# Lora matrices fetched by slot in order of use, batch 2's y from rounded parts, the mix's low parts on VectorE, gates transposed later

**Trace summary.** One profiled execution on the slowest core, in us unless ns is written; L12 is line 12 of the kernel. 1 busy time (PEld: TensorE's weight loads), 2 busy tenths in 40 slices (PEclk: granted clock), 3 DMA queues, 4 the chain that ended last, 5 costly groups with the idle time before them and its releaser, 6 DMA issues.

```text
span 96.5 us, 1620 instructions
## 1 busy us (share of the span) xinstructions
PE 91.1 (94%) x564; PEld 78.3 (81%) x564; DVE 62.6 (65%) x172; ACT 38.9 (40%) x75; POOL 9.4 (10%) x15
## 2 busy tenths in 40 slices
PE   3999899999999999999999999999999999999960
PEld 2489799984676695699899889989989988999950
DVE  2002429678978791899995988778678754376470
ACT  4002435449496052802940790673277015121010
POOL 0770000000019920000000000000000000000000
PEclk9999999999999999999999999999999999999999
DMA  1999999999999940089966900200020020020006
GB/s 12 306 414 252 399 422 433 420 416 417 401 382 346 402 197 12 0 245 392 301 262 173 375 8 0 109 0 0 0 109 7 0 109 0 0 109 3 0 6 211
DMA packets 4909, 18.45 MB, mean 191 GB/s; under 512 B 676, under 2 KB 932, under 8 KB 3878
## 3 DMA queue, kind: packets, MB, share of 16 engines
q1 hardware_dynamic: 3604, 15.87, 44.3%
q10 hardware_dynamic: 1154, 1.97, 5.5%
q0 software_dynamic: 144, 0.52, 1.3%
HBM read 16.26 MB, written 2.10 MB: 190 GB/s over the span
## 4 chain that ended last, share of the span: by engine, by line
PE 86%; DVE 6%; ACT 4%; issue 1%
PE bank L821 8%; PE bank L823 8%; PE bank L822 8%; PE bank L745 7%; PE bank L695 7%; PE bank L765 5%; PE bank L758 5%; PE bank L678 4%; PE bank L683 4%; PE bank L815 3%; ACT mix1h L363 3%; PE bank L734 3%; DVE mix1l L638 2%; PE bank L761 2%; PE bank L768 2%; PE bank L800 2%
## 5 line engine op out<-in xcount | busy, mean ns | idle before, releaser
L821 PE MATMUL bank<-mix1h,yTh 128*128 128x256 f32 (+1 forms) x52 | 16.3, 313 | 0.0
L823 PE MATMUL bank<-mix1h,yTl 128*128 128x256 f32 (+1 forms) x52 | 16.1, 309 | 0.0
L822 PE MATMUL bank<-mix1l,yTh 128*128 128x256 f32 (+1 forms) x52 | 16.0, 308 | 0.0
L560 DVE TENSOR_TENSOR cond1l<-cond1f,cond1h 128x1024 fp32r<-128x1024 f32 x12 | 14.5, 1222 | 2.2 <-ACT cond1h L343 2.2
L343 ACT CAST cond1h<-cond1f 128x1024 fp32r<-128x1024 f32 x12 | 12.5, 1049 | 0.0
L384 ACT ACTIVATE ex<-lg,top 128x8 f32<-128x8 f32 x8 | 2.4, 302 | 22.4 <-DVE top L496 22.4
L822 PEld LDWEIGHTS bank<-mix1l,yTh 128*128 128x128 f32 x52 | 9.8, 189 | 0.0
L821 PEld LDWEIGHTS bank<-mix1h,yTh 128*128 128x128 f32 x52 | 9.8, 189 | 0.0
L823 PEld LDWEIGHTS bank<-mix1h,yTl 128*128 128x128 f32 x52 | 9.8, 188 | 0.0
L695 PE MATMUL bank<-left,xT 128*128 128x84 f32 x64 | 7.8, 273 | 0.4 <-issue 0.4
L695 PEld LDWEIGHTS bank<-left,xT 128*128 128x128 f32 x64 | 7.5, 192 | 0.5 <-issue 0.5
(11 more groups left out here) (109 smaller groups left out, 181.3 us busy)
## 6 DMA issues: line engine op xcount, KB each, us to landing
cond1f<-cond_dram SPq DMA_DIRECT2D x8, 1024.0 KB, 8.6
xT<-xT_dram SPq DMA_DIRECT2D x4, 512.0 KB, 8.2
xn<-xn_dram SPq DMA_DIRECT2D x4, 512.0 KB, 9.3
out_dram<-out_sb ACTq DMA_DIRECT2D x7, 256.0 KB, 2.0
mix1f<-mix_dram SPq DMA_DIRECT2D x1, 784.0 KB, 13.5
head<-head_dram SPq DMA_DIRECT2D x1, 512.0 KB, 4.6
mix1f<-mix_dram SPq DMA_DIRECT2D x1, 512.0 KB, 14.3
head<-head_dram SPq DMA_DIRECT2D x1, 392.0 KB, 3.8
```

What stands on the lines that cost most here:

```text
L560: TT(cond1l[p][:, ks], cond1f[b % 3][:, ks], cond1h[p][:, ks].bitcast(fp32), ALU.subtract).then_inc(cond1_lo, 1)
L821: mm(ps, yTh[b % 2][:, k], h[:, k], start=k == 0, stop=False, skip_group_check=True)
L822: mm(ps, yTh[b % 2][:, k], l[:, k], start=False, stop=False, skip_group_check=True)
L823: return mm(ps, yTl[b % 2][:, k], h[:, k], start=False, stop=k == K - 1, skip_group_check=True)
```

**Old kernel.**

| what | value |
|---|---|
| time, median of 3 | 99.56 us |
| profiled execution | 98.61 us, span 96.5 us |
| TensorE matmul busy | 91.1 us (94%) |
| VectorE busy | 62.6 us (65%) |
| ScalarE busy | 38.9 us (40%) |
| GpSimd busy | 9.4 us (10%) |
| granted TensorE clock | 1.0 throughout |
| bias product (L860), in the chain that ended last | 0.59 us |
| L291, GpSimd's part of the mix's low parts | 2 x 2,344 ns |

**Reference program.**

```python
# x: (8, 128, 512); A, B of the lora by slot s0[b] of 32; V[s1[b]] of 16 (512 x 512)
def layer0(x):
    c = x @ W.T + b + 2.0 * (x @ A[s0]) @ B[s0]              # lora, rank 16
    logits = c @ Wr.T                                        # 4 experts, best 2, softmax of them
    return sum_e gate_e * (c @ A0[e].T) @ B0[e].T * 4.0      # rank 16
x = x + layer0(x)
def layer1(x):
    y = x @ V[s1].T                                          # one matrix for each batch
    probs = softmax(y @ Wg.T)                                # 8 experts, best 2, renormalized
    return y @ Wb.T + bb + sum_e p_e * (y @ A1[e].T) @ B1[e].T
x = x + layer1(x)
```

**Patch.** The lora's A and B are fetched with one transfer per batch, by a slot number read into a register, in a layout that needs no transpose; before, one gather fetched all of them and TensorE transposed them. The B product is made in two parts (batches 0 and 1; 2 to 7), and the bias is a row of it. y of batch 2 uses rounded parts. The mix's low parts are all made by VectorE. The transposes of the gated products stand later in TensorE's order (`late`). The diff, cut to its core:

```diff
-    PLAIN = (0, 2)
+    PLAIN = (0,)
...
+        lora = sb("lora", [P, NB, 2 * K * R])
...
+        ROWS = (2 * R + 1, NB * R)
+        LB = (0, ROWS[0])
+        loraB = sb("loraB", [P, K, sum(ROWS)])
...
+        def load_lora(eng, b):
+            s = eng.value_load(slots[0:1, b:b + 1], min_val=0, max_val=lora_dram.shape[0] - 1)
+            eng.dma_start(lora[:, b], lora_dram[bass.ds(s, 1)].rearrange("s p n -> p (s n)")
+                          ).then_inc(lora_in[b // 2], 16)
...
+            sp.wait_ge(slots_in, 16)
+            load_lora(sp, 1)
             load_x(0)
             sp.dma_start(up0f[:], up0_dram).then_inc(up0_in, 16)
             load_x(1)
-            sp.dma_start(up1f[:], up1_dram).then_inc(up1_in, 16)
+            load_lora(sp, 6)
+            load_lora(sp, 7)
             load_x(2)
             load_x(3)
-            sp.wait_ge(slots_in, 16)
+            sp.dma_start(up1f[:], up1_dram).then_inc(up1_in, 16)
...
-            pool.wait_ge(idx_ready, 1)
-            nc.gpsimd.indirect_dma_start(lora[:], None, lora_dram, bass.IndirectOffsetOnAxis(ap=idx[:, 0:1], axis=0)
-                                         ).then_inc(lora_in, 16)
+            nc.gpsimd.memset(loraB[:, :, LB[1] + 1:LB[1] + 2 * R], 0.0).then_inc(loraB_pad, 1)
...
-            pool.wait_ge(hw0_ready, 6)
-            for c in range(2):
-                pool.wait_ge(mix1_hi, c + 1)
-                half = slice(c * K // 2 * CA, (c + 1) * K // 2 * CA)
-                TT(mix1l[:, half], mix1f[:, half], mix1h[:, half].bitcast(fp32), ALU.subtract).then_inc(mix1_lo[0], 1)
-            pool.wait_ge(mix1_lo[0], 2)
...
+            for b in (0, 2, 3, 4, 5):
+                load_lora(act, b)
...
+            def left_A(j):
+                act.wait_ge(lora_in[j], 32)
+                for c in range(2):
+                    at = slice(0, R) if c == 0 else slice(R + Q0, 2 * R + Q0)
+                    copy(left[:, :, j, at], lora[:, 2 * j + c, 0:K * R].rearrange("p (k r) -> p k r", k=K)
+                         ).then_inc(leftA_ready[j], 1)
+
+            left_A(0)
             left_fold(0)
-            act.wait_ge(loraAT_done, 1)
-            aT = loraAT_ps[:].rearrange("p (k j c r) -> p k j c r", k=K, j=NP, c=2)
-            copy(left[:, :, :, 0:R], aT[:, :, :, 0]).then_inc(leftA_ready, 1)
-            copy(left[:, :, :, R + Q0:], aT[:, :, :, 1]).then_inc(leftA_ready, 1)
             act.wait_ge(up0_in, 16)
             copy(up0h[:], up0f[:]).then_inc(up0_hi, 1)
+            left_A(1)
             h0_copy(0)
             h0T_copy(0)
-            act.wait_ge(biasq_done, 1)
-            for u, (b0, b1) in enumerate(UNIT):
-                row = BROW[u]
-                act.wait_ge(own_ready, u + 1)
-                copy(own_lora[row:row + 1, b0:b1], biasq_ps[row:row + 1].rearrange("p (a q) -> p a q", a=1)
-                     .to_broadcast([1, b1 - b0, Q0])).then_inc(own_bias, 1)
+            left_A(2)
+            left_A(3)
...
             exp0(0)
+            hw0T_copy(0)
             act.wait_ge(up1_in, 16)
             copy(up1h[:], up1f[:]).then_inc(up1_hi, 1)
-            hw0T_copy(0)
+            act.wait_ge(up0_lo, 1)
+            copy(up0b[0:U0], up0l[0:U0]).then_inc(up0b_lo, 1)
             act.wait_ge(bias1_in, 32)
             copy(up0b[U0:2 * U0], biasf[U0:2 * U0]).then_inc(bias1_hi, 1)
-            act.wait_ge(up0_lo, 1)
-            copy(up0b[0:U0], up0l[0:U0]).then_inc(up0b_lo, 1)
             h0_copy(1)
             cond_hi(1, 0)
+            h0T_copy(1)
             cond_hi(1, 1)
             x_hi(1)
-            h0T_copy(1)
             y_copy(0)
             exp0(1)
+            cond_hi(2, 0)
+            yT_copy(0)
+            cond_hi(2, 1)
+            hw0T_copy(1)
+            hw0T_copy(2)
+            y_copy(1)
             act.wait_ge(mix1_in[0], 16)
             mix_hi(slice(0, K // 2 * CA))
             mix_hi(slice(K // 2 * CA, K * CA))
-            yT_copy(0)
+            x_hi(2)
             act.wait_ge(mix1_in[1], 16)
             mix_hi(slice(K * CA, K * M1))
-            hw0T_copy(1)
-            hw0T_copy(2)
-            y_copy(1)
             exp1(0)
 
             for b in range(1, NB - 2):
-                if b + 2 in ROUND:
-                    x_hi(b + 2)
-                    cond_hi(b + 2, 0)
+                cond_hi(b + 2, 0)
                 hwT_hi(b - 1)
                 yT_hi_copy(b)
-                if b + 2 in ROUND:
-                    cond_hi(b + 2, 1)
+                x_hi(b + 2)
+                cond_hi(b + 2, 1)
                 y_copy(b + 1)
                 exp1(b)
...
+            def lora_B(u):
+                b0, b1 = UNIT[u]
+                for j in range(b0 // 2, b1 // 2):
+                    dve.wait_ge(lora_in[j], 32)
+                at = LB[u] + b0 * R
+                nc.vector.tensor_copy(loraB[:, :, at:at + (b1 - b0) * R].rearrange("p k (b r) -> p k b r", r=R),
+                                      lora[:, b0:b1, K * R:].rearrange("p b (k r) -> p k b r", k=K)
+                                      ).then_inc(loraB_ready[u], 1)
+
+            def own(u):
+                b0, b1 = UNIT[u]
+                n = ROWS[u]
+                dve.wait_ge(loraq_done, u + 1)
+                nc.vector.scalar_tensor_tensor(
+                    own_lora[0:n, b0:b1], loraq_ps[u].rearrange("p (a q) -> p a q", a=1).to_broadcast([n, b1 - b0, Q0]),
+                    LORA_SCALE, mine[0:n, b0:b1].rearrange("p (b a) -> p b a", a=1).to_broadcast([n, b1 - b0, Q0]),
+                    ALU.mult, ALU.mult).then_inc(own_ready, 1)
...
+            lora_B(0)
             left_fold(1)
-            dve.wait_ge(loraBT_done, 1)
...
+            def mix_low(part):
+                cols = slice(0, K * CA) if part == 0 else slice(K * CA, K * M1)
+                dve.wait_ge(mix1_hi, 2 + part)
+                TT(mix1l[:, cols], mix1f[:, cols], mix1h[:, cols].bitcast(fp32), ALU.subtract).then_inc(mix1_lo[part], 1)
+
             route0(0)
-            dve.wait_ge(up1_hi, 1)
-            TT(up1l[:], up1f[:], up1h[:].bitcast(fp32), ALU.subtract).then_inc(up1_lo, 1)
+            lora_B(1)
             hw0T_low(0)
             x1_early(0)
             x1_early(1)
+            own(1)
+            dve.wait_ge(up1_hi, 1)
+            TT(up1l[:], up1f[:], up1h[:].bitcast(fp32), ALU.subtract).then_inc(up1_lo, 1)
...
             route0(1)
-            dve.wait_ge(mix1_hi, 3)
-            tail = slice(K * CA, K * M1)
-            TT(mix1l[:, tail], mix1f[:, tail], mix1h[:, tail].bitcast(fp32), ALU.subtract).then_inc(mix1_lo[1], 1)
+            cond_lo(2, 0)
             hw0T_low(1)
             hw0T_low(2)
+            cond_lo(2, 1)
             x1_pair(1)
+            x_lo(2)
             route1(0)
+            mix_low(0)
 
             for b in range(1, NB - 2):
-                if b > 1 and b + 2 in ROUND:
+                if b > 1:
                     cond_lo(b + 2, 0)
                 hwT_lo(b - 1)
                 yT_low(b)
                 if b == 1:
                     x1_pair(2)
-                    if b + 2 in ROUND:
-                        cond_lo(b + 2, 0)
-                if b + 2 in ROUND:
-                    cond_lo(b + 2, 1)
-                    x_lo(b + 2)
+                    mix_low(1)
+                    cond_lo(b + 2, 0)
+                cond_lo(b + 2, 1)
+                x_lo(b + 2)
+                if b == 1:
+                    route1(b)
                 finish(b - 1)
-                route1(b)
+                if b > 1:
+                    route1(b)
                 if b < 3:
                     x1_half(3, b - 1)
...
+            def lora_product(u):
+                pe.wait_ge(loraB_ready[0], 2)
+                if u:
+                    pe.wait_ge(loraB_ready[1], 1)
+                    pe.wait_ge(loraB_pad, 1)
+                    pe.wait_ge(left_rest[0], 1)
+                for k in range(K):
+                    last = mm(loraq_ps[u], loraB[:, k, LB[u]:LB[u] + ROWS[u]], probe0[:, k], start=k == 0, stop=k == K - 1)
+                last.then_inc(loraq_done, 1)
...
+            def y_product(b, amid=(), late=()):
                 n = NTH[b]
                 p = n % 2
+                if b >= 2:
+                    pe.wait_ge(y_ready, b)
+                pe.wait_ge(x1_hi, n + 1)
+                pe.wait_ge(cond1_hi, 2 * n + 2)
+                for k in range(K):
+                    mm(y_ps[b][:], x1h[p][:, k], cond1h[p][:, k], start=k == 0, stop=False)
+                pe.wait_ge(cond1_lo, 2 * n + 1)
+                for k in range(K // 2):
+                    mm(y_ps[b][:], x1h[p][:, k], cond1l[p][:, k], start=False, stop=False)
+                for step, of in amid:
+                    step(of)
+                pe.wait_ge(x1_lo, n + 1)
+                for k in range(K):
+                    mm(y_ps[b][:], x1l[p][:, k], cond1h[p][:, k], start=False, stop=False)
+                for step, of in late:
+                    step(of)
```

(145 more changed lines are left out.)

1 line of the change is left out of this document (removed).

**Predicted.** TensorE was taken to bound the kernel from the fold to the end, unless another engine comes last. Mix of batch 1 1.1 us late, less 0.7 us gained ahead, gave plus 0.4 us; predicted 99.8 us, range 98.2 to 101.3 us.

**After the run.** Run time went up by 3.7%.

The changed kernel takes 102.64 us (median of 5 executions, 102.44 to 103.85); the kernel before, run beside it, takes 99.38 us (98.61 to 99.68). The ratio is 1.0369, with a 95% interval of 1.0322 to 1.0416: slower by 3.7%, where 99.8 us was forecast. The profiled execution is the longest of the five, with the lowest granted clock (0.983 on the mean, 0.993 to 0.998 in the others), so its rows show the clock's part larger than the median has it; the profile before is that of its shortest execution (98.61 us), so differences between the two traces are larger than between the medians.

What follows compares the result with a forecast made beforehand.

Steps and rivals of the forecast that it cites:

- later low-rank wait: On TensorE in the batches behind the mix of batch 1: hardly more than the 0.4 us already lost.
- What bounds the stretch: From the fold to the end, TensorE's instructions follow one another, so work taken from it counts unless another engine comes last.
- its last low part: VectorE's last mix part, ready near 42.8 us on the old clock; the mix of batch 1 cannot start before it.
- the 0.7 us to be won ahead: Gain on TensorE where y of batch 0 starts, from less lora and bias work before the routing: 0.7 us.
- an earlier routing: Ahead of y of batch 0: the vector of batches 0 and 1 is ready about 1.4 us earlier.
- the second lora product: On TensorE just before the last probe batch: it returns 0.9 us of the gain ahead of y of batch 0.
- the sum: Whole kernel: mix 1.1 us late, less 0.7 us gained ahead, old pace behind it: plus 0.4 us; 99.8 us predicted.
- Lateness in the mix: Mix of batch 1 on TensorE: starts 1.1 us late, less 0.7 us gained ahead, plus 0.4 us.
- the tail: Mix's low part on VectorE: 2.36 us while GpSimd worked beside it, should fall to 1.2 us.
- the first part: The big part of the mix's low parts, now made by VectorE: costs 1.85 us by the cond rate.
- the batches behind it run at TensorE's pace as before: Batches behind the mix of batch 1: old pace on TensorE, so the loss stays plus 0.4 us.
- The saving: y of batch 2 on TensorE: from two groups of 1.72 us to three rounded products of 2.8 us, 0.65 us saved.

**Why the prediction was wrong.**

The forecast was 99.8 us, no change within 1%; the kernel takes 102.64 us, 3.7% more. The cause of the loss is that TensorE now waits for two queues, VectorE's and ScalarE's, which got more work between the routing and the fourth batch, in an order that puts what TensorE wants first behind what it wants later: TensorE's waits behind its first matmul grew from 0.8 to 3.5 us. No single wait makes it. Against the kernel before (ratio 1.0369 with all of the change), the kernel without the mix's low parts (they are left out, taken as zero) takes 1.0202 of it; with, besides, the gates transposed early again from batch 3 on and the copy of y's transpose put ahead of batch 2's casts, 1.0005. With the rounding of batch 2 undone and all the rest kept it takes 1.0156. The shares overlap, since one wait can have several causes. The 1.0005 does not prove that these are all the costs: leaving out the low parts takes 3.0 us from VectorE's queue, where the kernel before had 2.36 us for them, and the mix of batch 1 then starts 0.78 us earlier than before, which hides most of the 1.1 us that are lost between y of batch 3 and y of batch 4.

Two steps of the prediction failed. The mix of batch 1 was to start 0.4 us late and started 2.45 us late; and the batches behind it were to run at the old pace, with hardly more for a later low-rank wait, and lost another 1.3 us up to y of batch 7 (0.79 and 0.51 us, the slow clock between the mix and y of batch 3 not counted).

- **What bounds the stretch.** The prediction took TensorE as the bound with VectorE as the danger, and forecast that the mix of batch 1 would wait for its last low part. This mechanism is right: that part was forecast for 42.8 us in the times of the kernel before, so for 42.1 us with the 0.7 us to be won ahead, and ended at 44.08 us, and the mix started right behind it, at 44.17 us instead of 41.72 us. VectorE was busy for 18.66 us from the routing of batches 2 to 7 to the gates' rest of batch 1 before, and for 22.24 us in the same stretch after.
- **Sizes that were wrong, ahead.** 0.7 us were to be won before y of batch 0; of the prediction's own terms there, 1.4 us for an earlier routing less 0.9 us for the second lora product, 0.5 us are left. Measured: 20.88 us before, 20.84 us after. TensorE's first product with `up0`, which needs the routing of batches 0 and 1, starts at 18.05 us instead of 18.97 us, 0.9 us earlier and not 1.4 us, and the second lora product behind it takes 0.8 us back. In the profiled execution the fold ended 0.75 us later than before (9.99 us, 9.24 us before), but that is not the whole reason: with only the copy of y's transpose moved it ended at 9.25 us, and y of batch 0 still started at 20.80 us. What holds this stretch stays open.
- **A wait that was not in the sum.** ScalarE's first cast of batch 2's matrix stood ahead of the copy of y's transpose and waited until 27.73 us for its transfer, issued at 13.71 us. TensorE lost 0.83 us there and transposed layer 0's gated products later, and VectorE stood still for 1.78 us until they came; the sum let VectorE wait for ScalarE's copy of x alone (0.69 us). With the copy put first VectorE waits 0.68 us for them, and y of batch 2 and the mix of batch 1 start 1.1 us earlier.
- **Lateness in the mix, the larger of the two failed steps.** 1.1 us less 0.7 us won ahead, 0.4 us, was forecast; 2.45 us came. The parts, from start to start on TensorE: 0.4 us late at y of batch 2, less 0.5 us that this y saves; 0.9 us before the low-rank addition of batch 0, whose gates' rest stood behind 1.78 us of the mix's low part; 0.4 us for x of batches 4 and 5; 1.1 us for the tail; 0.15 us of slower first instructions behind the waits. The durations were forecast well (1.85 us for the first part, 1.78 us measured; 1.2 us for the tail, 1.22 us measured); the waits in the queue, and what stands behind what in it, were not. Without the mix's low parts the mix starts 1.82 us earlier.
- **The step "the batches behind it run at TensorE's pace as before".** They do not. From y of batch 3 to y of batch 4 it took 8.53 us before and 9.32 us after, and 9.56 to 9.69 us in the five experiments whose clock stayed full there. The trace's account: VectorE now routes batch 1 ahead of the output additions of batch 0, ScalarE's cast of batch 4's matrix stands behind the store of these and waits 2.39 us, and the gates' rest of batch 1 stands behind that cast's rest, another 0.54 us of TensorE's waiting. No run put this order back, so its price is read from the traces and not shown by an experiment. And every later batch takes 8.22 to 8.26 us instead of 8.07 us: the late transpose of the gates leaves 1.0 us of TensorE's work to cover a transpose, a copy and a subtraction, and ScalarE copies y's transpose only after the gates', so that the next mix waits too. With the early transpose the interval is 8.06 us again. The prediction treated moving a transpose as free because TensorE's work stays the same.
- **The clock.** In the profiled execution the granted clock fell behind these waits; it is told at the end. It was not in the sum, and it is not needed for the loss: the execution with a mean clock of 0.998 took 102.58 us.
- **The saving.** y of batch 2 became shorter, as forecast: from its start to the second of the additions behind it 4.09 us before and 3.57 us after, 0.52 us where 0.65 us was forecast. Waits elsewhere took it back.
- **The sum.** From 99.56 us and 0.4 us it comes to 99.96 us; 99.8 us was put down.

The Trainium skill says in "TensorE: Matmul & The Clock Gate", section "Architectural detail: the array is 16× 32×32, not 1× 128×128", that ScalarE and VectorE take their instructions strictly first in, first out. By that rule a result waits for all that stands in front of it, and the trace agrees: the gates' rest had its input from ScalarE at 39.94 us, but started at 40.86 us, at the end of the mix's low part in front of it. What remains open is how much of the loss the rounding of batch 2 would cost with a better order of VectorE's queue, and what the orders put back are worth with the mix's low parts kept; neither was run.

**What to carry to other kernels.**

When work is moved to an engine that is not the bottleneck, write down its queue in order with the time at which the bottleneck wants each result: what counts is not the idle share (35% here) but what stands in front of the wanted result when its input arrives. A transpose, copy and subtraction in three engines is a chain whose length must be covered by the bottleneck's own work between its first and last link; moving the first link later by 1.4 us cost 0.18 us in every batch. A cast that waits for a transfer should stand behind the copies that do not. And a store is an instruction in the queue that issues it: here ScalarE waited 2.39 us at one, with work behind it that TensorE wanted.

**What the runs showed of the hardware.**

The same subtraction is slower on VectorE beside GpSimd: a rest of 512 columns took 0.69 us alone and 2.11 us with the mix's first part back on GpSimd (from 36.26 to 38.37 us, while GpSimd subtracted until 37.83 us), and the mix's tail of 1024 columns 1.22 us alone, 2.36 us beside GpSimd in the kernel before. The Trainium skill, "GPSIMD Engine Reference", section "1. Specifications", says that the two engines share their SBUF interfaces and contend for VectorE instructions with two SBUF inputs; the trace agrees, with these numbers.

TensorE's clock fell in the changed kernel. By windows (columns: length, busy time and instructions of TensorE, its weight loads, VectorE, ScalarE and GpSimd, granted clock, share and rate of the transfers):

```profile
41.00:44.00 3.00, 1.66 (x10) 1.31 (x10) 3.00 (x6) 1.37 (x2) 0.00 (x0) 1.00 0.00 0
44.00:49.00 5.00, 4.83 (x21) 4.86 (x22) 3.70 (x9) 0.30 (x1) 0.00 (x0) 0.66 0.20 36
49.00:54.00 5.00, 4.46 (x27) 3.65 (x26) 3.88 (x11) 2.64 (x5) 0.00 (x0) 1.00 0.56 228
```

From 41 to 44 us TensorE was busy for 1.66 of 3.00 us, at the full 2.4 GHz; from 44.2 us on its mix instructions of 392 columns started 0.33 us apart instead of 0.18 us, at the lower level of 1.2 GHz, until about 47.7 us. Over the ten instructions that were this slow it cost about 1.5 us in this execution. It does not follow every time: with the gates transposed early from batch 3 on TensorE was busy for the same 1.66 us from 41 to 44 us, and the clock stayed at 1.0. So such waits can have a second price, and not in every execution. Whether it makes a kernel scatter more is not shown: 102.44 to 103.85 us here and 98.61 to 99.68 us before, but only 102.13 to 102.56 us with the mix's first part back on GpSimd, where TensorE waited as long.
